# ScalarE's mask one place earlier in attention, and the first four tiles' weights in the order q, v, k

## The diff under test

In the order of the projections, the first four tiles go through the weights as q, v, k instead of q, k, v; the loads of wv and wk are issued in that order too. All later tiles keep q, k, v. In attention ScalarE computes the mask of tile it+1 at the end of step it, ahead of the eviction of the values of tile it-3, where before it computed the mask of tile it at the start of step it, behind that eviction of the step before.

```diff
-        units = [(p, t) for p in range(3) for t in range(4)]
+        units = [(p, t) for p in (0, 2, 1) for t in range(4)]
         units += [(p, t) for t in range(4, 14) for p in range(3)]
@@ gpsimd, projections
                 gp.dma_start(out=wq[:]...).then_inc(s_w[0], 16)
+                gp.dma_start(out=wv[:]...).then_inc(s_w[2], 16)
                 gp.dma_start(out=wk[:]...).then_inc(s_w[1], 16)
-                gp.dma_start(out=wv[:]...).then_inc(s_w[2], 16)
@@ scalar, attention
                 for it in range(NT + 3):
-                    if 1 <= it < NT:
-                        mask(a, it)
                     n = it - 1
                     if 0 <= n < NT:
                         a.wait_ge(c_sh, n + 1)
@@
                         a.activation(pt[n % 2][:], ptr(n), AF.Copy).then_inc(c_pt, 1)
+                    if it + 1 < NT:
+                        mask(a, it + 1)
                     n = it - 3
                     if 0 <= n < NT:
                         a.wait_ge(c_av, n + 1)
```

More of the change, by code:

```diff
@@ L376, in _ @@
                              in_=Wq.rearrange("(kc p) j -> p kc j", p=128)).then_inc(s_w[0], 16)
+                gp.dma_start(out=wv[:].rearrange("p (kc j) -> p kc j", j=E),
+                             in_=Wkv.rearrange("(kc p) j -> p kc j", p=128)[:, :, E:2 * E]).then_inc(s_w[2], 16)
                 gp.dma_start(out=wk[:].rearrange("p (kc j) -> p kc j", j=E),
                              in_=Wkv.rearrange("(kc p) j -> p kc j", p=128)[:, :, 0:E]).then_inc(s_w[1], 16)
-                gp.dma_start(out=wv[:].rearrange("p (kc j) -> p kc j", j=E),
-                             in_=Wkv.rearrange("(kc p) j -> p kc j", p=128)[:, :, E:2 * E]).then_inc(s_w[2], 16)
                 gp.dma_start(out=wwinb[:].rearrange("p (kc j) -> p kc j", j=2 * H),
```

## The computation

```python
def attn(x, Wq, Wkv, q_g, q_b, k_g, k_b, Wwin, bwin, Wout):      # E = 1024, H = 16, D = 64, K = 17
    q = _ln(silu(x @ Wq).reshape(B, L, H, D), q_g, q_b)           # layer norm over each head
    kv = silu(x @ Wkv)
    k = _ln(kv[..., :C].reshape(B, L, H, D), k_g, k_b)
    v = kv[..., C:]                                               # no layer norm
    wp = silu(x @ Wwin + bwin)
    width = sigmoid(wp[..., :H]) * 8 + 0.5
    sharp = sigmoid(wp[..., H:]) * 9.5 + 0.5
    scores = stack([einsum('blhd,blhd->blh', q, k_pad[:, w:w + L]) for w in range(K)]) * SCALE
    soft_mask = sigmoid((width[..., None] - abs(arange(K) - 8)) * sharp[..., None])
    a = softmax(scores - (1 - soft_mask) * 10000)
    out = sum(a[..., w][..., None] * v_pad[:, w:w + L] for w in range(K))
    return silu(out.reshape(B, L, C) @ Wout)

def ffn(x, w1, b1, w2, b2):        # 1024 -> 4096 -> 1024, values rounded to 1/256
    h = pwlin_gelu(round256(x @ w1 + b1))
    return round256(round256(h) @ w2 + b2)

xn = _layernorm(x)                 # x: 4 x 4096 x 1024
return x + attn(xn, ...) + ffn(xn, ...)
```

## Baseline

| | us |
|---|---|
| median of 3 runs (lowest to highest) | 897.92 (896.66 to 902.51) |
| the profiled execution | 899.9, span of its slowest core 898.3 |
| spans of the 8 cores | 883.0 to 898.3 |
| PE, DVE, ACT, POOL busy in the span | 775.4, 643.9, 582.3, 368.9 |
| first projection matmul (it waits for wq) | 31.08 |
| first tile of weights q, k, v; then tile 4's q | 31.08 to 92.62 |
| attention's softmax, from its first rows to the last | about 273 to 368 |

### Profiler output for the unedited kernel

One profiled execution on the slowest core, in us unless ns is written; L12 is line 12 of the kernel. 1 busy time (PEld: TensorE's weight loads), 2 busy tenths in 40 slices (PEclk: granted clock), 3 DMA queues, 4 the chain that ended last, 5 costly groups with the idle time before them and its releaser, 6 DMA issues.

```text
span 898.3 us, 17549 instructions; the slowest of 8 cores (883.0 to 898.3 us)
## 1 busy us (share of the span) xinstructions
PE 775.4 (86%) x5808; PEld 377.7 (42%) x5808; DVE 643.9 (72%) x838; ACT 582.3 (65%) x819; POOL 368.9 (41%) x265
## 2 busy tenths in 40 slices
PE   0797899997982557888889999999999999999998
PEld 0343444443532446533333444444444444444443
DVE  3396499986867769488877757898668588788422
ACT  1495888985984546676777776676676767667200
POOL 1042132331436635087777634344334444444100
PEclk9998999997995555799999999999999999999999
DMA  8976144441337972289864532433524325242791
GB/s 184 192 100 117 48 118 118 97 95 36 59 74 116 156 144 74 70 186 205 182 182 134 182 95 82 144 93 86 161 71 142 105 83 165 73 151 71 218 357 69
DMA packets 80936, 113.06 MB, mean 126 GB/s; under 512 B 7728, under 2 KB 56880, under 8 KB 80592
## 3 DMA queue, kind: packets, MB, share of 16 engines
q1 hardware_dynamic: 62752, 83.48, 30.6%
q0 software_dynamic: 15072, 25.23, 19.2%
q10 hardware_dynamic: 3024, 3.24, 1.1%
HBM read 116.15 MB, written 29.39 MB: 162 GB/s over the span
## 4 chain that ended last, share of the span: by engine, by line
PE 46%; issue 4%; DVE 3%; DMA 2%; ACT 2%; SPq 0%; DVEq 0%; ACTq 0%
PE PA L958 23%; PE PB L305 17%; PE PT L941 3%; PE PA L305 3%; DVE ghi L992 2%; DMA out<-xe 1%; DMA xe<-res 1%; ACT ghi L1078 1%; DVE att L1043 1%; ACT att L1084 1%; DVE hm L1036 0%; DVE yq L996 0%; ACT ix L1060 0%; ACT glo L1075 0%; ACT hidA L1072 0%
## 5 line engine op out<-in xcount | busy, mean ns | idle before, releaser
L1105 POOL TENSOR_TENSOR ghi<-ghi,glo 128x512 f32<-128x512 f32 x128 | 185.0, 1445 | 230.5 <-ACT ghi L1078 230.4
L305 PE MATMUL PB<-xnT,w1t 128*128 128x512 bf16 x768 | 181.4, 379 | 2.4 <-DVE hm L1036 2.4
L393 POOL TENSOR_TENSOR sv<-sv,bmean 128x1024 f32<-128x1024 f32 (+1 forms) x33 | 62.6, 1914 | 183.2 <-DVE bvar L442 183.2
L992 DVE SCALAR_TENSOR_TENSOR ghi<-hm,ghi 128x512 f32<-128x512 int32 x128 | 134.9, 1054 | 0.0
L1060 ACT ACTIVATE ix<-PB,b1i 128x512 bf16<-128x512 f32 x96 | 65.9, 687 | 103.1 <-PE PB L305 73.3
L958 PE MATMUL PA<-w2t,hidA 128*128 128x512 bf16 x496 | 118.1, 379 | 0.0
L1036 DVE SCALAR_TENSOR_TENSOR hm<-PB,b1s,ix 128x512 int32<-128x512 f32 x96 | 72.1, 751 | 61.8 <-ACT ix L1060 55.7
L305 PEld LDWEIGHTS PB<-xnT,w1t 128*128 128x128 bf16 x768 | 74.8, 98 | 94.0 <-issue 4.3
L996 DVE SCALAR_TENSOR_TENSOR yq<-glo,ghi 128x512 int32<-128x512 f32 x128 | 95.7, 748 | 0.2
L1075 ACT ACTIVATE glo<-ix,cg 128x512 f32<-128x512 bf16 x128 | 90.8, 710 | 0.3
L1078 ACT ACTIVATE ghi<-ix,cg 128x512 f32<-128x512 bf16 x128 | 90.8, 709 | 0.0
(11 more groups left out here) (115 smaller groups left out, 1185.2 us busy)
## 6 DMA issues: line engine op xcount, KB each, us to landing
w2t<-w2b SPq DMA_DIRECT2D x98, 256.0 KB, 2.9
xr<-xm SPq DMA_DIRECT2D x16, 512.0 KB, 7.2
w2b<-w POOLq DMA_DIRECT2D x16, 512.0 KB, 6.6
w1t<-w POOLq DMA_DIRECT2D x8, 1024.0 KB, 12.5
xe<-xm SPq DMA_DIRECT2D x32, 256.0 KB, 3.8
res<-att SPq DMA_DIRECT2D x32, 256.0 KB, 4.6
w2big<-w2b SPq DMA_DIRECT2D x14, 512.0 KB, 11.9
vw<-v_s SPq DMA_DIRECT2D x32, 192.0 KB, 4.0
```

Source lines behind the costliest of these rows:

```text
L305: ins = pe.matmul(ps1(g), w1t[:, (i // 4) * 4096 + kc * 512 + (i % 4) * 128:(i // 4) * 4096 + kc * 512 + (i % 4 + 1) * 128], xnT[:, kc * T ...
L393: gp.tensor_tensor(s, s, m.unsqueeze(2).broadcast_to([np_, H, D]), ALU.subtract).then_inc(p_c, 1)
L992: vraw.step(v.scalar_tensor_tensor(ghi[g % 3][:], hm[g % 3][:], 4.0, ghi[g % 3][:], ALU.mult, ALU.mult))
L1105: gp.tensor_tensor(ghi[g % 3][:], ghi[g % 3][:], glo[g % 3][:], ALU.subtract).then_inc(f_dg, 1)
```

## Measured

About level: a run takes 0.43% less time than it did.

The changed kernel takes 0.9957 of the time of before, 95% interval 0.9937 to 0.9977: about 3.9 us less. The medians of that comparison are 900.12 us (892.26 to 992.84, 23 runs) after and 900.39 us (895.53 to 987.49, 23 runs) before. Both medians count the executions in which one die ran at a lower clock, 9 of the 23 after (without them the median after is 894.9 us), and the ratio leaves those out.

What follows compares the result with a forecast made beforehand. The prediction took TensorE's waits for ScalarE as the loss in the projections and its standing amid the values' products as attention's limit. It summed 897.9 - 6 (order) - 1 (mask) = 891 us, range 884 to 899.

Steps and rivals of the forecast that it cites:

- the gaps of TensorE behind the first eight q and k units: Projections, first four tiles: TensorE waits 2.15, 4.02 and 4.16 us for ScalarE, about 15 us lost by tile 4.
- a store of v would still be waited for: Projections: the second store of v still stands behind a load of x needing tile 4's normalization; some 5 us on ScalarE.
- an earlier mask is worth little in attention: Attention: VectorE waits 13.3 us for the mask, but moving it earlier shortens only the rest, 1 us.
- TensorE's standing in the middle of the values' products: Attention: TensorE stands 14.5 us there with no engine to wait for, claimed as the limit.
- The first step that failed: Projections: some 5 us of ScalarE's wait for a store of v would pass mostly under two further units of TensorE.
- The term that was mis-sized: Projections: of about 15 us lost by TensorE before tile 4, the new order saves about 6.
- this backlog: Projections, tile 4 on: later normalization of the k units leaves ScalarE and VectorE several microseconds behind, with little slack.
- The second term: Attention: the mask computed earlier saves 1 us.

## Afterwards

### Why the prediction was wrong, and in what it was right

**The cause of the measured 0.9957.** The order q, v, k alone took 0.9956 of the time of before, and the earlier mask alone 0.9997. With q, v, k, TensorE runs through the first twelve units with one wait of 0.98 us (0.3 to 1.5 over the cores), because four v units without layer norm come between four and six units with it. Before, eight units with layer norm came in a row; TensorE waited 2.15 and 4.02 us behind them, and another 4.16 us after ScalarE had stood 8.44 us for a store of v. With a third buffer for evicted v units in the old order, the first two waits stayed and the last one went. With the new order the projections end 3.8 us earlier (231.5 to 227.7 us after the first projection matmul, mean of the 8 cores), about the 3.9 us of the ratio.

**Right: the place, the direction, and that the mask is no limit.** The forecast saw the gaps of TensorE behind the first eight q and k units as the loss, and the changed order as what closes them. It expected that a store of v would still be waited for, because it goes out behind a load of x that needs VectorE's normalization of tile 4: after, that normalization ends at 63.90 us, the load goes out at 63.97 and the store at 64.39. It also said that an earlier mask is worth little in attention. With the mask alone, VectorE waited 1.5 us for the mask instead of 9.4, and 10.8 for the scores instead of 3.2 (mean of the 8 cores). Its reason, that TensorE's standing in the middle of the values' products is the limit there, was not tested.

**The first step that failed: a wait for the store that was to lie under TensorE's work.** The forecast expected some 5 us of waiting on ScalarE for a store of v, mostly under two further units of TensorE. The size was near, 3.99 us, and TensorE itself waited only 0.98 us at that place. But ScalarE came to the first k unit that much later, VectorE was idle for 7.19 us ahead of it, and the six layer-norm units behind it then filled both engines (14.99 and 14.92 of 16 us busy), so TensorE paid at tile 4: 5.41 us ahead of its q (5.4 on every core), until ScalarE had evicted the transposed x of that tile. With a third buffer for evicted v units, which takes the wait away, VectorE was idle for 3.73 us at that place, TensorE waited 2.1 to 2.5 us ahead of tile 4's q, the projections ended another 3.5 us earlier, and the kernel took 0.9923 (0.9898 to 0.9948) instead of 0.9957 (0.9937 to 0.9977). The intervals of the two times overlap; the stage shows it more clearly. The wait was not under TensorE's work; it was paid two units later.

**The term that was mis-sized.** The forecast counted 6 of some 15 lost microseconds as saved in the projections, with no sum behind the 6 (the 15 are those of one core: the last of the three waits, 4.16 us there, was 1.2 to 4.3 over the cores); 3.8 were. The wait for the store can account for the difference: without it, by the third buffer, the same order ends the projections 7.3 us ahead of the kernel before. The head start over the kernel before was larger on the way, 8.0 us at tile 4's q, but only 0.8 at tile 5's v, where VectorE and ScalarE are late with the layer norms, and 2.2 at tile 6's. That loss on the way is not the store's: with three buffers in either order 9.6 us become 1.7 there too. The forecast named this backlog; that it gave it too little weight is not shown.

**The second term.** It counted 1 us for the mask; the run with the mask alone gives 0.9997 with 0.9975 to 1.0019, so nothing that can be measured. From the first to the last tile of attention's softmax it took 86.7 us with the late mask and 87.4 with the early one (mean of the 8 cores).

**The range.** The forecast of 891 us (884 to 899) was built on a median of 897.92 for the kernel before. In the comparison that followed the same kernel's median was 900.39 and the changed one's 900.12, outside the range. A forecast of 7 us less stood against 3.9 by the ratio, so the gain was put nearly twice too high. That alone would not have left the range, since 0.9957 of 897.92 is 894.1; a reserve for the level of the medians was missing.

**What stays open.** Between tile 5's v (0.8 us ahead) and the last one (3.8 us ahead) the changed kernel wins back some 3 us; which wait of the old order is paid there was not separated. It was not tried either to let ScalarE evict tile 4's transposed x ahead of the k units, where it lay ready for 11 us, nor what lets TensorE stand in the middle of the values' products.

### What to carry to other kernels

Where engines are nearly full on the mean of a stage, an interleaving that only moves their load keeps less than the gap that it closes; here 3.8 of 8.0 us. Read, in windows as long as a few units, which engine is idle where, because TensorE can pay behind a burst for idle time of VectorE and ScalarE ahead of it. A wait on an engine that is off the critical path can cost nearly its full length if a burst of that engine's work stands behind it; here 4 us for a store cost 3.5 us at the end. Where an earlier operation frees a waiting engine, ask which of its other inputs comes last, since here the wait for a mask only became a wait for scores.

### What the runs showed of the hardware

Unexpected was how far VectorE's normalization of x depends on GpSimd. In the trace of the changed kernel the same instruction takes 0.81 us where GpSimd is idle, and 2.42 us where GpSimd's subtraction has begun 0.02 us before it. From 35 us on, over the 8 cores, all 24 that ran with no such subtraction under way took 0.81 us, and the 72 beside one took 1.91 to 2.55:

```profile
75.62 0.81 DVE L418 TENSOR_SCALAR xn<-xr,xst,xrs 128x1024 bf16<-128x1024 f32 x1
```

```profile
92.67 1.89 POOL L393 TENSOR_TENSOR sv<-sv,bmean 128x1024 f32<-128x1024 f32 x1 [6.39 <-DVE bvar L442]
92.69 2.42 DVE L418 TENSOR_SCALAR xn<-xr,xst,xrs 128x1024 bf16<-128x1024 f32 x1
```

So a burst of layer norms, in which GpSimd is at work too, costs VectorE more than its instructions alone. The Trainium skill, "SBUF — State Buffer", section Terms, says that VectorE and GpSimd arbitrate for one shared pair of ports, held for a whole instruction while the other blocks. These rows agree with it nearly: held until the subtraction's end, 1.87 us on, the normalization would by an estimate have taken 1.87 + 0.81 = 2.68 us, and it took 2.42.

From 79 to 95 us of the changed kernel, five table loads of 1.28 us each, between square roots and the other functions, are 6.4 of ScalarE's 14.92 busy microseconds. No run tried to save any of them:

```profile
81.97 1.28 ACT L581 ACT_TABLE_LOAD   x1
...
84.52 1.28 ACT L561 ACT_TABLE_LOAD   x1
```

The unit of 16 matmuls that follows TensorE's wait of 5.41 us takes 5.42 us; the one before the wait takes 3.62. The granted clock is 1.00 from 75.62 to 79.20 us, the higher of its two levels (2.4 GHz), and 0.50 from 84.64 to 86.60, the lower one (1.2 GHz):

```profile
core 7: us, PE busy (x) PEld busy (x) DVE busy (x) ACT busy (x) POOL busy (x), PEclk, DMA share, GB/s
75.62:79.20 3.58, 3.58 (x17) 1.47 (x15) 1.24 (x2) 3.46 (x4) 0.00 (x0) 1.00 0.45 146
84.64:86.60 1.96, 1.96 (x5) 0.71 (x6) 1.95 (x1) 1.95 (x2) 1.63 (x2) 0.50 0.00 0
```
